# Second layer's larger score block as three fp32r products of split queries and keys

**Trace summary.** How to read it: one execution, slowest core, us unless ns; L and a number is a source line. 1 busy time by engine, 2 the same in 40 slices (tenths; PEclk the granted TensorE clock), 3 DMA queues, 4 the chain that set the end, 5 groups by cost and what they waited for, 6 DMA issues and landing times.

```text
span 1403.8 us, 28565 instructions
## 1 busy us (share of the span) xinstructions
PE 1297.7 (92%) x9244; PEld 1155.2 (82%) x9244; DVE 999.0 (71%) x2071; ACT 798.9 (57%) x1543; POOL 455.3 (32%) x490
## 2 busy tenths in 40 slices
PE   5898874899999999599999999999999999999998
PEld 4566643688888888489899899899998998998997
DVE  5698864677777777657677677676776676776655
ACT  4232314466666666356666666666666666666664
POOL 1066777401101112435334242262162253341110
PEclk9999987999999999799999999999999999999999
DMA  9994234798888988501010010010010010000000
GB/s 305 420 371 138 98 113 166 267 309 294 297 300 292 300 301 296 188 27 35 16 32 24 16 43 12 15 52 0 22 45 0 30 37 15 26 26 1 9 1 9
DMA packets 58383, 173.67 MB, mean 124 GB/s; under 512 B 10064, under 2 KB 26960, under 8 KB 56144
## 3 DMA queue, kind: packets, MB, share of 16 engines
q1 hardware_dynamic: 35952, 103.61, 20.8%
q0 software_dynamic: 21504, 67.13, 15.1%
q10 hardware_dynamic: 864, 2.12, 0.4%
HBM read 86.83 MB, written 85.98 MB: 123 GB/s over the span
## 4 chain that ended last, share of the span: by engine, by line
PE 63%; DMA 11%; issue 8%; DVE 7%; POOL 5%; ACT 4%; SPq 2%; another core or an unknown queue 0%; DVEq 0%; POOLq 0%; ACTq 0%
PE bank L851 18%; DMA experts<-in_moe_in 10%; PE bank L856 9%; PE bank L903 7%; PE bank L840 5%; POOL y_rows L436 5%; PE bank L886 4%; PE bank L876 4%; PE bank L944 3%; PE bank L769 2%; PE bank L877 2%; PE bank L887 2%; DVE experts L1575 1%; DVE experts L1562 1%; PE bank L626 1%
## 5 line engine op out<-in xcount | busy, mean ns | idle before, releaser
L851 PE MATMUL bank<-layer_r 128*128 128x256 f32 x2048 | 308.2, 288 | 9.4 <-issue 4.9
L1367 DVE TENSOR_TENSOR layer_r<-W,layer_r 128x1024 fp32r<-128x1024 f32 (+2 forms) x229 | 256.4, 1120 | 47.9 <-ACT layer_r L1186 47.8
L851 PEld LDWEIGHTS bank<-layer_r 128*128 128x128 f32 x2048 | 266.2, 191 | 14.1 <-issue 12.8
L1186 ACT ACTIVATE layer_r<-W 128x1024 fp32r<-128x1024 f32 (+2 forms) x226 | 221.7, 981 | 59.6 <-PE bank L903 37.5
L581 POOL TENSOR_TENSOR layer<-layer 128x256 f32<-128x256 f32 x120 | 87.3, 728 | 423.9 <-ACT layer L1261 423.5
L769 PE MATMUL bank<-experts_r 128*96 128x512 f32 x768 | 194.0, 402 | 5.8 <-DVE experts_r L1550 5.6
L544 POOL DMA_INDIRECT rows<-y_rows,sidx x128 | 170.3, 1330 | 51.6 <-issue 29.1
L856 PE MATMUL bank<-layer_r 128*128 128x256 f32 x1024 | 175.4, 283 | 0.0
L769 PEld LDWEIGHTS bank<-experts_r 128*96 128x96 f32 x768 | 121.1, 163 | 54.9 <-issue 7.8
L436 POOL DMA_INDIRECT y_rows<-W x128 | 131.4, 1026 | 62.4 <-issue 55.7
L856 PEld LDWEIGHTS bank<-layer_r 128*128 128x128 f32 x1024 | 145.6, 192 | 0.0
(11 more groups left out here) (143 smaller groups left out, 2281.2 us busy)
## 6 DMA issues: line engine op xcount, KB each, us to landing
y_rows<-D SPq DMA_DIRECT2D x32, 1024.0 KB, 38.5
experts<-y_rows POOLq DMA_DIRECT2D x64, 512.0 KB, 4.9
y_rows<-experts SPq DMA_DIRECT2D x64, 512.0 KB, 4.7
W<-in_w SPq DMA_DIRECT2D x32, 416.0 KB, 5.1
experts<-in_moe_in SPq DMA_DIRECT2D x64, 192.0 KB, 4.9
experts<-in_moe_down SPq DMA_DIRECT2D x64, 96.0 KB, 4.6
y_rows<-W POOLq DMA_INDIRECT x128, 2.5
rows<-y_rows,sidx POOLq DMA_INDIRECT x128, 2.9
```

The source lines that it names most:

```text
L851: pe.matmul(out, Whi1[s][:, c * step + at:c * step + at + P], x_[:, c, :], start=(n == 0 and c == 0 and x_ is hi), stop=False, skip_group_ ...
L1186: nc.scalar.activation(Whi1[i % 2][:, 0:W.shape[1]], W, ACT.Copy).then_inc(S["d_whi"], 1)
L1367: return nc.vector.tensor_tensor(dst, src, hi.bitcast(F32), ALU.subtract)
```

**Starting point.**

- median of 3 runs: 1404.16 us
- the profiled execution: its own time / its span: 1405.73 us / 1403.8 us
- mean granted TensorE clock: 0.976
- busy: TensorE / VectorE / ScalarE / GpSimd: 92% / 71% / 57% / 32%
- share of TensorE in the chain that ended last: 63%
- larger block of scores (L876): 128 pairs of instructions, 378 ns each by the rows
- smaller block (L877), one of two instructions: 274 ns
- ScalarE copy of 128 x 256 to fp32r (L1028): 403 ns
- VectorE's operations in a head with a combine, 1121.96 to 1126.1 us: 3.64 us

**Computes.**

```python
q, k, v = silu(x @ Wq), silu(x @ Wk), silu(x @ Wv)      # 256 x 128 each
scores  = (q @ k.T) * decay                             # lower triangle, 256 x 256
o       = scores @ v
out     = rmsnorm(o) * sigmoid(x @ Wg) @ Wout           # summed over the heads
```

**Patch.** The queries and the first 128 keys lie next to each other in the tile of the SiLU's output (256 and 128 columns). ScalarE copies these 384 columns to fp32r (`qkhi`), VectorE subtracts to get the low part (`qklo`), and the larger block of scores becomes three fp32r products in place of one in fp32. The two new tiles are in the space of `x4hi` and `x4lo`, the FFN's split input, which is not in use while the heads run. The smaller block stays fp32 and is now issued first. On VectorE the low part of head h+1 comes after the weights' low part in head h and before the combine, the normalisation and the gating. Two semaphores of the start are merged into others.

```diff
+        qkhi, qklo = (v.rearrange("p a b -> p (a b)")[:, 0:SEQ + P] for v in (x4hi, x4lo))
...
             def d_scores(b, h):       # TensorE
                 pe.wait_ge(S["d_qk"], b * H1 + h + 1)
                 after(pe, "d_p", b * H1 + h - 1)
                 qk = qkD[h % 2]
-                pe.matmul(bank[3 + h % 2][:, 0:SEQ], qk[:, 1, 0:P], qk[:, 0, :], start=True, stop=True)
                 pe.matmul(bank[3 + h % 2][:, SEQ:SEQ + P], qk[:, 1, P:SEQ], qk[:, 0, P:SEQ],
-                          start=True, stop=True).then_inc(S["d_s_ps"], 1)
+                          start=True, stop=True)
+                pe.wait_ge(S["d_qk_hi"], b * H1 + h + 1)
+                pe.wait_ge(S["d_qk_lo"], b * H1 + h + 1)
+                for n, (k_, q) in enumerate(((qkhi, qkhi), (qkhi, qklo), (qklo, qkhi))):
+                    ins = pe.matmul(bank[3 + h % 2][:, 0:SEQ], k_[:, SEQ:SEQ + P], q[:, 0:SEQ],
+                                    start=(n == 0), stop=(n == 2))
+                ins.then_inc(S["d_s_ps"], 1)
...
             def d_silu(b, h):         # ScalarE, after the SiLU of queries and keys
+                copy(qkhi, qkD[h % 2].rearrange("p a b -> p (a b)")[:, 0:SEQ + P], "d_qk", b * H1 + h + 1, "d_qk_hi")
                 act.wait_ge(S["d_g_ps"], b * H1 + h + 1)
...
+            def d_low_qk(b, h):       # VectorE
+                dve.wait_ge(S["d_qk_hi"], b * H1 + h + 1)
+                low_part(qklo, qkD[h % 2].rearrange("p a b -> p (a b)")[:, 0:SEQ + P], qkhi).then_inc(S["d_qk_lo"], 1)
...
                 if front:             # VectorE's turn
+                    d_low_qk(b, 0)
                     for h in range(H1):
                         d_mask(b, h)
                         if 0 < h <= OUT_SPLIT:
                             dve.wait_ge(S["d_ghi"], b * OUT_SPLIT + h)
                             low_part(glo[(h - 1) % 2], gD[(h - 1) % 2], ghi[(h - 1) % 2]).then_inc(S["d_glo"], 1)
                         refill(b, H_USE + h, True, back)
+                        if h + 1 < H1:
+                            d_low_qk(b, h + 1)
                         if back and h == 0:
                             d_result(b - 1)
                         ...
                         if ahead and 2 <= h < 2 + TOPK:
                             d_combine(b + 1, h - 2)
                         if ahead and h == 11:
                             d_norm3(b + 1)
                         ...
                         d_gate(b, h)
...
-            sp.dma_start(nrm[:], norm1).then_inc(S["norm_loaded"], 16)
+            sp.dma_start(nrm[:], norm1).then_inc(S["w0o_loaded"], 16)
```

More of the change, by code:

```diff
@@ L266, in build @@
         NAMES = """
-        x_first x_loaded ident_loaded consts_loaded small_loaded w0_loaded w0o_loaded norm_loaded nslope_ready decay0_exp
-        decay1_exp decay0_ready bf_ready cleared_v pool_filled
+        x_first x_loaded ident_loaded consts_loaded small_loaded w0_loaded w0o_loaded nslope_ready decay0_exp
+        decay1_exp decay0_ready bf_ready pool_filled
         a_w0hi a_w0lo a_xlo a_bqz
@@ L276, in build @@
         d_sidx d_wcur d_comb_steps d_ln3_steps d_var3 d_rstd3 d_xh3 d_x3T_ps d_x3T d_x3lo d_x4lo d_whi d_wlo d_v_ps d_v
-        d_qk_ps d_qk d_g_ps d_g d_s_ps d_p d_o_ps d_go d_sq d_ssq d_y_ps d_ssq_ps d_var d_rms d_x3
+        d_qk_ps d_qk d_qk_hi d_qk_lo d_g_ps d_g d_s_ps d_p d_o_ps d_go d_sq d_ssq d_y_ps d_ssq_ps d_var d_rms d_x3
         d_ln4_steps d_var4 d_rstd4 d_xh4 d_x4T_ps d_x4T d_h_ps d_sg d_h d_hhi d_hlo d_down d_ghi d_glo d_out d_stored
@@ L644, in a_out @@
                 if b == 0:
-                    pe.wait_ge(S["w0o_loaded"], 32)
+                    pe.wait_ge(S["w0o_loaded"], 48)
                     pe.wait_ge(S["x_loaded"], 16)
@@ L744, in _ @@
             a_value(0)
-            pe.wait_ge(S["bf_ready"], 2)
-            pe.wait_ge(S["cleared_v"], 1)
+            pe.wait_ge(S["bf_ready"], 3)
             for b in range(NB + 1):
@@ L1111, in _ @@
             decay(0, D0, "decay0_exp", range(H0 // 2))
-            act.wait_ge(S["cleared_v"], 1)
+            act.wait_ge(S["bf_ready"], 1)
             a_vals(0)
@@ L1299, in _ @@
             nc.vector.memset(vz[0], 0.0)
-            nc.vector.memset(vz[1], 0.0).then_inc(S["cleared_v"], 1)
+            nc.vector.memset(vz[1], 0.0).then_inc(S["bf_ready"], 1)
             nc.vector.memset(seen_b[:], 0.0)
@@ L1760, in _ @@
             d_low3(0)
-            dve.wait_ge(S["norm_loaded"], 16)
+            dve.wait_ge(S["w0o_loaded"], 48)
             for h in range(H1):
```

**Forecast.** TensorE was taken to set the second layer's time. Its saving of 9 us, less 3.5 us at turn starts and 7 us in head 11, gave +1.5 us: 1405.5 us, no change, range 1399 to 1411.

**Outcome.** The edit cost 0.70% of the run time.

| | before | changed |
|---|---|---|
| median, same chip | 1403.93 us (6 runs, 1401.85 to 1408.12) | 1413.65 us (6 runs, 1412.58 to 1416.77) |
| ratio | | 1.0070, 95% interval 1.0053 to 1.0087: slower |
| the profiled execution's span | 1403.8 us | 1411.0 us |
| busy: TensorE / VectorE / ScalarE / GpSimd | 92 / 71 / 57 / 32% | 92 / 77 / 61 / 32% |
| mean granted TensorE clock | 0.976 | 0.976 |

The kernel became 9.7 us slower; 1405.5 us, range 1399 to 1411, had been forecast.

A forecast was written before the change was run, and what follows sets the result against it.

The forecast's parts named there:

- the normalisation in head 11: Head 11: the new subtraction, waiting for the copy, precedes VectorE's normalisation and delays the gate; 1.0 us, seven times, 7 us.
- TensorE saves 0.07 us a head, 9 us in all: Second layer, 128 heads: three fp32r products (0.36 us) replace one fp32 product (0.43 us) on TensorE.
- The new VectorE operation takes 0.55 us, the copy 0.5: Each head: VectorE's 384-column subtraction put at 0.55 us (0.42 to 0.64), ScalarE's copy at 0.5 us.
- In an ordinary head both fit: Ordinary heads: copy and subtraction, about 1.2 us after the SiLU, hide behind over 2 us of remaining TensorE work.
- The way to slower that was named: Eight combine heads: VectorE's 4.2 us against 4.1, lateness gathering; 5.6 us more, 1411 us; slower by over 0.3% given 0.22.
- The start of a turn: Turn starts: the low part is ready after TensorE reaches the scores; 0.35 us wait, more in the first turn, about 3.5 us.

**Why the prediction was wrong.**

The change replaced one fp32 product a head by three fp32r products and paid with a ScalarE copy and a VectorE subtraction of 384 columns in every head. The forecast was no change, 1405.5 us; measured were 1413.65 us, 9.7 more than before. TensorE did gain 9 us, but three losses outweigh it: 8 us where the next sequence is normalised in head 11, 6.1 us in the heads with a combine, near 6 us at the starts of the turns. The main cause of the difference to the forecast is a collision of VectorE's combine with GpSimd's sum of squares, 6.1 us, which the forecast had at zero; the largest loss of all is the normalisation in head 11, which it had nearly right.

- **TensorE saves 0.07 us a head, 9 us in all: right.** Ordinary intervals between the larger blocks went from 4.17 to 4.10 us, and with the split made only for head 0 of each turn, while the other heads multiplied old values, 4.10 or 4.11 stood in every ordinary head.
- **The new VectorE operation takes 0.55 us, the copy 0.5: right.** They took 0.56 and 0.52.
- **"In an ordinary head both fit", and the heads with a combine were counted in: this is the step that failed.** It summed operations at the durations that they had before, and a later place changed a duration. The low part moved a turn's first combine from 2.3 to 3.1 us behind the start of the mask, onto GpSimd's addition of the squares. The combine's two instructions, at most 486 ns each before, took up to 1565, and 55 of 128 took over 900; the intervals behind heads 2 to 10 were 4.10 to 4.74 us long, 264.9 us over seven turns where 4.10 or 4.11 each gives 258.7. With GpSimd's addition made to wait for the combine, and no work left out, all combines were back at 485 ns or less and these intervals at 258.7 us; that kernel's total, 1412.45 us, did not show it, as its executions were, by an estimate from their spans, some 4 us longer ahead of the second layer, for no known cause. The Trainium skill, "SBUF — State Buffer", section "Who interferes with whom", states that a VectorE instruction with two inputs in SBUF contends with a GpSimd instruction that reads SBUF, for the second input comes through an interface that the two share. This case's trace agrees: the combine has both inputs in SBUF and grew from 0.88 to 1.36 and 1.55 us for the pair, while the gating and the mask, each with one input from PSUM, kept 0.42 beside the same addition.
- **The way to slower that was named, 5.6 us because VectorE's 4.2 us do not fit into 4.1: right in size, wrong in kind.** The operations do fit: with that wait on GpSimd the same eight followed each other in 4.10 us.
- **The normalisation in head 11: right in mechanism, 7 us forecast, 8 measured.** TensorE's wait for the gating went from 0.50 to 1.36 us. The intervals behind heads 11 and 12 went from 63.4 to 70.4 us, and the 1.0 us that TensorE's gain was worth there is lost besides. With the statistics ahead of the low part 3.4 us of it came back; the rest stayed, now as a wait for the low part.
- **The start of a turn: 3.5 us forecast, near 6 measured.** The low part is not ready when TensorE reaches the scores. The seven intervals into a turn grew by 0.55 us each on average, 3.9 in all, and lost the 0.5 of TensorE's gain; in the first turn the larger block came 1.0 us later than the shift of the small block explains and the next interval was 0.39 us longer. The wait behind the small block, about 0.43 us, explains most of a turn's share; some 0.2 us of it I could not attribute.

The terms together: -9 + 6.1 + 8 + 6 = 11 us; the second layer shows 10.3 and the 1.0 ahead of its first block, the median 9.7. The difference is within what the first part of the program varies by. With GpSimd's addition behind the combine and the statistics of head 11 ahead of the low part, all work kept, 1405.69 us were measured and the second layer took 752.7 us in place of 762.2. That this is the total that the forecast gave is chance: it is another kernel, and the forecast had the normalisation and the turn starts too small.

Within the heads the low part is what costs, not the copy: with the copy in every head and the low part only in head 0 of a turn (the others multiply an old one) the kernel took 1403.71 us, as long as before (ratio 0.9997, 0.9981 to 1.0012).

**What to carry to other kernels.**

When a change puts an operation ahead of others on VectorE, list what GpSimd does at the new times of those behind it; their durations hold only as long as they meet the same neighbours. An instruction with two SBUF inputs that slides onto a GpSimd addition can be held until the addition is over (0.95 to 1.57 us in place of 0.48 here), and a wait that keeps the two apart gives it back. And an operation put ahead of the longest stretch of a late engine (here the normalisation) costs its own time plus its wait for its input, even where the engine, as here before the change, is idle 29% of the time.

**What the runs showed of the hardware.**

- One instruction of the combine beside GpSimd's 0.73 to 0.79 us addition: up to 1565 ns, against 486 at most without it. Each of the 55 that took over 0.9 us ended 0.28 to 0.30 us behind the addition's end; GpSimd's additions themselves took up to 1.06 us where a combine was running first. The combine did not grow beside the gather's indirect DMA (0.88 us for the pair within a 1.80 us gather in the kernel before).
- The hold works the other way too: GpSimd's root took 0.72 us alone and 1.00 when it was started 0.15 us into VectorE's 0.56 us low part.
- The Trainium skill, "SBUF — State Buffer", section "Who interferes with whom", states that the order of issue decides who blocks. The root agrees, and so does the combine at 1138.88, which began 0.12 us behind the addition and was the one that grew. The combine at 1134.49 does not: its second instruction began at 1134.88 by its row, the addition at 1134.99, and the instruction grew to 1.16 us while the addition stayed at 0.76. The one at 1038.57 began 0.50 us ahead of its addition, long enough to be over by then, and took 1.56 us; what held it in that half microsecond, in which a gather of 2.06 us was ending, is open. So the order of the starts in the rows does not tell who is held.
- A gather on GpSimd that started inside VectorE's 128x1024 low part (two inputs in SBUF, 1.22 us) ended 0.87 to 0.96 us behind that one's end, all 48 of them in the kernel before, at 1.30 to 1.94 us; the other 80 took 1.01 us as a rule. Spans on GpSimd are rough, and no run tests this by itself. In the changed kernel gathers reached 2.07 us, and in the rows at 1134.99 and 1039.08 the addition began within 0.03 us of a gather's end.
- An fp32r product of 128 x 256 moves TensorE on by 0.12 us and an fp32 one of the same size by 0.43, so three in place of one save only a sixth.
